# Exponentials of an attention kernel with a constant scale and no bias operand

**Profiler page.** The page is one execution under the profiler, slowest core; times in us unless marked ns, Lnnn a source line. Parts: engine busy times, 40 slices in busy tenths (PEclk is TensorE's granted clock), DMA queues, the critical chain, the costliest instruction groups (busy, mean ns, idle before and its releaser), DMA issues. The chain is left out here.

```text
span 2078.2 us, 31638 instructions
## 1 busy us (share of the span) xinstructions
PE 1719.3 (83%) x9784; PEld 746.7 (36%) x9785; DVE 476.2 (23%) x1312; ACT 1428.2 (69%) x1589; POOL 195.4 (9%) x332
## 2 busy tenths in 40 slices
PE   3994787877777777777777777677999999999994
PEld 3872111111111111111111111365666666666653
DVE  6882000000000000000000000484711111111178
ACT  1664999999999999999999999532322222222241
POOL 0000000000000000000000000022022222222173
PEclk9997999999999999999999999887999999999998
DMA  3333010101011111111010100514111111111253
GB/s 122 122 127 97 21 42 20 40 20 39 21 34 27 33 28 30 31 28 33 24 36 23 38 20 20 192 41 147 41 46 46 44 44 45 45 43 45 68 158 118
DMA packets 119003, 114.40 MB, mean 55 GB/s; under 512 B 47912, under 2 KB 102448, under 8 KB 118960
## 3 DMA queue, kind: packets, MB, share of 16 engines
q1 hardware_dynamic: 111136, 91.32, 14.3%
q0 software_dynamic: 7824, 22.55, 3.6%
HBM read 77.12 MB, written 36.70 MB: 55 GB/s over the span
## 5 line engine op out<-in xcount | busy, mean ns | idle before, releaser
L746 ACT ACTIVATE prf<-scf,below,unit_of_scores 128x1024 f32<-128x1024 f32 x1024 | 1121.4, 1640 | 9.9 <-PE scf L704 9.9
L704 PE MATMUL scf<-Qf,Kf 64*128 64x512 f16 x2048 | 394.0, 388 | 253.8 <-ACT prf L746 233.0
L721 PE MATMUL accf<-prf,V_f 128*32 128x512 f32 x4096 | 546.8, 606 | 0.6 <-ACT prf L746 0.6
L704 PEld LDWEIGHTS scf<-Qf,Kf 64*128 64x128 f16 x2048 | 96.8, 93 | 805.6 <-ACT prf L746 778.4
L762 DVE COPY acc_sbf<-accf 128x512 f32<-128x512 f32 x32 | 22.1, 691 | 1047.1 <-PE accf L721 1047.1
L1339 PE MATMUL Y<-W,hT 128*128 (+1 forms) x832 | 197.3, 380 | 1.6 <-DVE O L1438 1.1
L1315 PE MATMUL GP<-W,xsT 128*128 (+1 forms) x416 | 196.9, 596 | 0.0
L1319 PE MATMUL UP<-W,xsT 128*128 (+1 forms) x416 | 195.5, 592 | 0.0
L1391 ACT ACTIVATE hT<-HT 128x512 f32<-128x512 f32 x104 | 62.1, 597 | 163.6 <-PE HT L1328 163.6
L1339 PEld LDWEIGHTS Y<-W,hT 128*128 128x128 f32 x832 | 149.9, 190 | 18.9 <-issue 2.9
L1385 ACT ACTIVATE h<-GP 128x512 f32<-128x512 f32 x104 | 62.1, 597 | 131.3 <-PE GP L1315 131.3
(11 more groups left out here) (190 smaller groups left out, 1073.1 us busy)
## 6 DMA issues: line engine op xcount, KB each, us to landing
Kf<-KT SPq DMA_DIRECT2D x256, 64.0 KB, 2.1
YS<-ys SPq DMA_DIRECT2D x88, 128.0 KB, 1.7
VF<-V SPq DMA_DIRECT2D x16, 512.0 KB, 3.4
Qf<-QT SPq DMA_DIRECT2D x256, 32.0 KB, 1.8
V_f<-VF SPq DMA_DIRECT2D x32, 256.0 KB, 2.8
W<-in_L_ffn_w SPq DMA_DIRECT2D x16, 512.0 KB, 11.4
x<-in_L_attn_x SPq DMA_DIRECT2D x4, 1024.0 KB, 10.9
KT<-KP SPq DMA_DIRECT2D x16, 256.0 KB, 2.4
```

The lines of the kernel that those rows point to most:

```text
L704: ins = pe.matmul(sc[SC[s]][:, j * QC:(j + 1) * QC], K[head][part, k * P:(k + 1) * P], Q[head][part, n * QC:(n + 1) * QC], start=True, sto ...
L721: ins = pe.matmul(acc[head][c * VW:(c + 1) * VW, :], V32[head][:, k, :], pr[at % NP][:, j * QC:(j + 1) * QC], start=(k == 0), stop=(k == K ...
L746: nc.scalar.activation(pr[s % NP][:, 0:w], sc[SC[s]][:, 0:w], ACT.Exp, bias=sb["top" if shifted else "below"][:], scale=sb["unit"][:]).the ...
```

**Timings so far.**

| what | value |
|---|---|
| time, median of 3 runs | 2082.78 us (2082.56 to 2083.72) |
| profiled execution: its own time, its span | 2079.97 us, 2078.2 us |
| busy over the whole span | TensorE 83%, ScalarE 69%, VectorE 23% |
| stretch from 194 to 1314 us (attention): ScalarE busy | 1120.00 of 1120.00 us, 1023 instructions |
| the same stretch: TensorE busy | 886.29 us |
| the same stretch: granted TensorE clock | 1.00 of full |

**Task.**

```python
q = _layernorm(q, q_gamma, q_beta)
k = _layernorm(k, k_gamma, k_beta)
logits = jnp.einsum('bhsd,bhtd->bhst', q, k) / (math.sqrt(Dh) * T)
att = jax.nn.softmax(logits, axis=-1)
out = jnp.einsum('bhst,bhtd->bhsd', att, v)
```

**Modification.** The factors of q and k in the guarded branch get a fixed product, 2^16: k's factor is the smaller of its own fit (now 2^13 over its power) and what makes the product 2^16. The scale of the exponential in that branch is then a number known when the program is built, and its bias (20 less the bound) is left out; numerator and denominator of the softmax change by the same factor. The other branch keeps its operands.

```diff
+FIT_K = 2.0 ** 13
+PRODUCT = 2.0 ** 16
...
-            link(v.tensor_scalar(fit[:], fit[:], FIT, None, ALU.mult))
-            link(v.tensor_tensor(sb["unit"][:], power[:, 0:1], power[:, 1:2], ALU.mult))
-            link(v.tensor_scalar(sb["unit"][:], sb["unit"][:], 1.0 / (FIT * FIT * DH ** 0.5), None, ALU.mult))
+            link(v.tensor_scalar(fit[:, 0:1], fit[:, 0:1], FIT, None, ALU.mult))
+            link(v.tensor_scalar(fit[:, 1:2], fit[:, 1:2], FIT_K, None, ALU.mult))
+            link(v.tensor_scalar(power[:, 0:1], power[:, 0:1], PRODUCT / FIT, None, ALU.mult))
+            link(v.tensor_tensor(fit[:, 1:2], fit[:, 1:2], power[:, 0:1], ALU.min))
+            link(v.tensor_tensor(sb["unit"][:], fit[:, 0:1], fit[:, 1:2], ALU.mult))
+            link(v.reciprocal(sb["unit"][:], sb["unit"][:]))
+            link(v.tensor_scalar(sb["unit"][:], sb["unit"][:], 1.0 / DH ** 0.5, None, ALU.mult))
...
-            link(v.tensor_scalar(sb["below"][:], sb["guard"][:], -1.0, TOP, ALU.mult, ALU.add))
...
-                nc.scalar.activation(pr[s % NP][:, 0:w], sc[SC[s]][:, 0:w], ACT.Exp,
-                                     bias=sb["top" if shifted else "below"][:], scale=sb["unit"][:]).then_inc(exp_done, 1)
+                if shifted:
+                    nc.scalar.activation(pr[s % NP][:, 0:w], sc[SC[s]][:, 0:w], ACT.Exp, bias=sb["top"][:],
+                                         scale=sb["unit"][:]).then_inc(exp_done, 1)
+                else:
+                    nc.scalar.activation(pr[s % NP][:, 0:w], sc[SC[s]][:, 0:w], ACT.Exp,
+                                         scale=1.0 / (PRODUCT * DH ** 0.5)).then_inc(exp_done, 1)
```

More of the change, by code:

```diff
@@ L1674, in build @@
             "unit": sbuf("unit_of_scores", [P, 1], F32),
-            "below": sbuf("below", [P, 1], F32),
             "top": sbuf("top_power", [P, 1], F32),
```

**Outcome.** Faster: a run takes 8.7% less time than it did.

The changed kernel takes 1901.54 us (median of four runs, 1896.85 to 1902.83); the kernel before took 2082.67 us beside it. The ratio is 0.9126, with a 95% interval from 0.9109 to 0.9142: 181.1 us less. The profiled execution of the changed kernel has a span of 1898.7 us, 179.5 us less than that of before.

The account below looks back on a forecast made before the run. The prediction took ScalarE's exponentials in attention as the limit: 1024 x 0.179 = 183 us less, plus 1 us of setup, so 2082.8 - 182 = about 1900 us, with 1882 to 1930 us in 8 of 10 cases.

Parts of the forecast that it names:

- ScalarE's exponentials set the pace of attention: In attention, 1024 exponentials keep ScalarE busy 1121.4 us, 1095 ns each; each ns saved is worth 1.02 us at the end.
- Scale and bias as operands in memory cost 179 ns together: In each attention exponential of the branch that ran, removing both saves 179 ns, 183 us over 1024; period about 916 ns.
- A bias that is left out is no operand in memory: In attention's exponentials, an unwritten bias costs no memory operand; if one operand stayed, about 1991 us, one in twenty.
- TensorE keeps up, needing 0.82 us per group: In attention, TensorE takes 1.64 us for two groups, under the 0.916 us period per group, so ScalarE stays the limit.
- Setup gains well under 1 us: In setup, three small VectorE operations are added, well under 1 us together; the sum counts 1 us.
- The way to slower: In attention, denser TensorE work halves the granted clock: 1.64 us per group, about 2640 us; slower was given 0.02.

**Why the prediction was right.**

The forecast was 1900 us (1882 to 1930), faster with a chance of 0.95; measured were 1901.54 us. The cause of the gain is that each of the 1024 exponentials, which set the pace of attention, no longer takes its scale and its bias from memory: 177 ns less for each, 181 us in all. Point by point:

- *ScalarE's exponentials set the pace of attention, so each ns taken from one shows at the end 1024 times.* Right. The stage lost 181.3 us of ScalarE busy time and the whole kernel 181.1 us. No other engine took over: ScalarE's idle time at the exponentials is 10.5 us after the change and was 9.9 us.
- *Scale and bias as operands in memory cost 179 ns together, read from the 383 ns of a 256-column instruction with neither and the 562 ns of one with both.* Right. An exponential of 1024 columns went from 1095 to 918 ns, 177 less. That this is the main cause was shown: with both operands put back as tiles and every computed value kept, the kernel took 2083.83 us again, 1.0005 times the kernel before (0.9996 to 1.0015), at 1096 ns for each exponential. With only the scale as a tile it took 1988.74 us (1005 ns), with only the bias 1988.60 us (1006 ns). The cost belongs to the operands, about 89 ns each, and not to the new factors of q and k or to the size of the exponentials' values. The prediction took the price from mean durations without saying why these could be compared, and that part was luck: the 562 ns are a mean of instructions in bursts of four, whose records overlap (busy time over count is 15.4/32 = 481 ns) but are not lengthened (all 32 lie between 554 and 570 ns), whereas in the long stream the mean durations of the exponentials differ by 357 ns (1640 and 1283).
- The Trainium skill, ScalarE: Activation LUTs, section "What ACT_TABLE_LOAD costs", says that each pointer operand of one element per partition adds about 93 ns to an instruction with immediate scale and bias. The runs here agree nearly: 87 to 91 ns in a stream of 1024 of them.
- *A bias that is left out is no operand in memory, because Silu without one takes as long as a copy* (597 ns for 512 columns, both). Right: the exponentials after the change list the scores alone as their input, and putting a tile of zeros in as the bias cost 88 ns each.
- *TensorE keeps up, needing 0.82 us per group.* The conclusion was right, and the size too high. With the exponentials cut to half their columns (half of them left out), TensorE became the limit and the kernel took 1766.72 us, at 1.53 us for two groups, 0.765 for one. The mis-sized term was the score matmuls: 0.32 us was read for a pair standing alone, and the second pair was taken to cost as much; issued together, the two pairs take 0.53 us and not 0.64. The estimate also left out the matmuls that end each of the 32 heads, 0.59 us a head; with them TensorE needs 0.785 us per group over the whole stage. The forecast did not hang on it, as all these numbers are under 0.918.
- *Setup gains well under 1 us.* Right: VectorE reached the next step 0.55 us later, and the first exponential still started 0.3 us earlier than before, so nothing of it shows in the time.
- *The way to slower, a granted clock that falls when TensorE works more densely,* did not happen: it stayed at 1.00 in the stage, also with TensorE busy for 795.57 of 796 us.

**What to carry to other kernels.**

Where ScalarE sets the pace of a long stage of equal instructions, count the operands that each of them fetches from memory: a scale or a bias that can be made a number when the program is built was worth about 89 ns an instruction here, 8% of one of 1024 columns. The price of the two was the same at 256 columns (179 ns, by the records) as at 1024 (177), so it goes by the instruction and not by its width. It could be read from other lines of the same trace, by two instructions of equal width with and without the operands, each alone or in a short burst so that its record is not lengthened; then check, from a stretch in which the next engine does not wait, that it can follow the new pace. For the cost of one instruction in a stream use busy time over count, not the mean duration.

**What the runs showed of the hardware.**

- The mean record of an exponential is longer than its share of the stream, and the two do not move alike: 1642 ns against 1096 with two operands, 1429 against 1005 with the scale, 1283 against 918 with none. The records shrink by 359 ns where the cost shrinks by 178, so a saving read from the exponentials' mean durations would have been twice too large. The shortest of the 1024 records tell it rightly: 1195 ns with two operands, 1105 with the scale, 1106 with the bias, 1018 with none. Why the records lengthen along the stream was not tried.
- What is left above the elements is small: by the widths of 256 and 512 columns (383 and 597 ns) 1024 columns take 856 ns, and an exponential without operands takes 918 in a stream, 62 more. The Trainium skill, Perfetto Trace Analysis, section "Optimizing Scalar/DVE Operations", gives ScalarE about 51 ns of access overhead an instruction on PSUM and about 93 on SBUF, and says that the recorded latency is about twice that as part of it overlaps with the next instruction. The exponentials read PSUM and write SBUF, and the 62 ns lie between the two; the lone records of 256 columns, 383 ns for 214 ns of elements (256 x 0.836) and so 169 above them, are nearer to twice the larger figure than to twice the smaller.
- Two pairs of half-array score matmuls (64 rows) take 0.53 us back to back, and one pair between a wait and the value matmuls 0.32 us. Why a pair alone costs more than half of two was not tried.
- TensorE's busy time overstates its need: 93% of the stage in the changed kernel, where 0.785 of 0.918 us per group, 86%, is what it needed once ScalarE no longer held it up (0.765 within a head).
